# An interaction network (CIN) kernel: the small product G in two row groups and two PSUM banks, and a ring of four banks in place of five

**Profile.** How to read it: one execution, slowest core, us unless ns; L and a number is a source line. 1 busy time by engine, 2 the same in 40 slices (tenths; PEclk the granted TensorE clock), 3 DMA queues, 4 the chain that set the end, 5 groups by cost and what they waited for, 6 DMA issues and landing times.

```text
span 1415.4 us, 26075 instructions
## 1 busy us (share of the span) xinstructions
PE 1330.7 (94%) x5628; PEld 986.0 (70%) x5628; DVE 1120.5 (79%) x2978; ACT 806.7 (57%) x2805; POOL 1005.0 (71%) x870
## 2 busy tenths in 40 slices
PE   1779999999999999999999999999999999999997
PEld 1456676777677776777677776777767777777776
DVE  3378898888888888888888888888888887766562
ACT  1356665566666655666565566665565655545461
POOL 7587877777777777777777778777777776643340
PEclk9999999999999999999999999999999999999999
DMA  5532222222212221222222222212222222120000
GB/s 171 180 73 66 63 66 67 52 59 61 59 45 61 66 66 47 64 59 53 51 63 66 58 53 66 59 44 57 65 67 54 56 64 54 40 64 2 3 2 1
DMA packets 132158, 83.72 MB, mean 59 GB/s; under 512 B 93871, under 2 KB 99247, under 8 KB 131776
## 3 DMA queue, kind: packets, MB, share of 16 engines
q1 hardware_dynamic: 121792, 79.89, 20.4%
q0 software_dynamic: 10240, 2.64, 2.3%
HBM read 75.91 MB, written 3.94 MB: 56 GB/s over the span
## 4 chain that ended last, share of the span: by engine, by line
PE 73%; POOL 8%; DVE 7%; issue 6%; ACT 3%; DMA 1%; SPq 1%; DVEq 1%; ACTq 0%; POOLq 0%
PE Y L689 16%; PE Y L690 16%; PE Y L691 16%; PE pX L598 13%; POOL acc L338 4%; DVE prod L384 4%; PE pG L610 3%; POOL rows L305 3%; PE pP L622 3%; DVE acc L420 3%; ACT scaled L532 3%; PE pP L667 1%; PE pG L622 1%; PE pG L586 1%; PE pP L662 1%
## 5 line engine op out<-in xcount | busy, mean ns | idle before, releaser
L532 ACT ACTIVATE scaled<-Y,eT 128x128 f32<-128x128 f32 x2560 | 729.4, 370 | 544.9 <-PE Y L691 528.8
L420 DVE SCALAR_TENSOR_TENSOR acc<-Y,eT,acc 128x128 f32<-128x128 f32 x2560 | 713.7, 342 | 214.3 <-PE Y L691 172.5
L689 PE MATMUL Y<-k1H,xH 128*128 128x512 f32 x1280 | 645.2, 504 | 4.2 <-DVE acc L420 2.7
L338 POOL TENSOR_TENSOR acc<-acc,scaled 128x512 f32<-128x512 f32 x384 | 506.6, 1319 | 156.8 <-ACT scaled L532 149.1
L691 PE MATMUL Y<-k1H,xL 128*128 128x512 f32 x1280 | 506.1, 395 | 0.0
L690 PE MATMUL Y<-k1L,xH 128*128 128x512 f32 x1280 | 506.1, 395 | 0.0
L305 POOL DMA_INDIRECT rows<-in_table,idx x300 | 298.1, 994 | 50.1 <-issue 23.6
L689 PEld LDWEIGHTS Y<-k1H,xH 128*128 128x128 f32 x1280 | 241.8, 189 | 101.7 <-DVE acc L420 31.6
L690 PEld LDWEIGHTS Y<-k1L,xH 128*128 128x128 f32 x1280 | 243.1, 190 | 92.5 <-issue 50.0
L334 POOL TENSOR_TENSOR acc<-scaled 128x512 f32<-128x512 f32 x128 | 165.8, 1295 | 163.3 <-ACT scaled L532 162.8
L691 PEld LDWEIGHTS Y<-k1H,xL 128*128 128x128 f32 x1280 | 240.7, 188 | 57.1
(11 more groups left out here) (56 smaller groups left out, 295.9 us busy)
## 6 DMA issues: line engine op xcount, KB each, us to landing
prod<-e SPq DMA_DIRECT2D x224, 240.0 KB
eRep<-e SPq DMA_DIRECT2D x32, 240.0 KB
rows<-in_table,idx POOLq DMA_INDIRECT x300
eBlk<-eT SPq DMA_DIRECT2D x256, 10.0 KB
e<-rows SPq DMA_DIRECT2D x192, 20.0 KB
G<-in_k SPq DMA_DIRECT2D x1, 2560.0 KB, 11.2
mixed<-e SPq DMA_DIRECT2D x32, 80.0 KB
k<-in_k SPq DMA_DIRECT2D x1, 2560.0 KB
```

Source lines behind the costliest of these rows:

```text
L338: pool.tensor_tensor(total, total, scaled[:, i, :], ALU.add).then_inc(add_done, 1)
L420: dve.scalar_tensor_tensor(total, Y[s % RING][:, q * H:(q + 1) * H], eT[:, g % 2, c, m:m + 1], total, ALU.mult, ALU.add).then_inc(stt_done, 1)
L532: o = act.activation(scaled[:, a, q * H:(q + 1) * H], Y[s % RING][:, q * H:(q + 1) * H], ACT.Copy, scale=eT[:, g % 2, c, m:m + 1])
L689: pe.matmul(y_, xH[:, half, x], k1H[:, w], start=True, stop=False)
```

**Old kernel.**

- time, median of 3 runs: 1427.83 us
- time of the profiled execution: 1417.3 us
- its span: 1415.4 us
- PE busy: 1330.7 us (94%)
- DVE busy: 1120.5 us (79%)
- POOL busy: 1005.0 us (71%)
- ACT busy: 806.7 us (57%)
- granted clock of PE: 0.995
- share of PE in the chain that ended last: 73%

**Computes.**

```
# e: (1024, 40, 16) fp32, rows gathered from 40 tables by ids; k0, k1, k2: (128, h, 40)
x = e
for k in (k0, k1, k2):
    x = einsum('bhd,bmd,ohm->bod', x, e, k)     # h = 40, 128, 128
    outputs.append(sum(x, axis=-1))             # z1, z2, z3: (1024, 128)
h = concatenate([z1, z2, z3, dense_ctx], axis=1)      # (1024, 400)
h = maximum(h @ W_top1 + b_top1, 0)             # 512
h = maximum(h @ W_top2 + b_top2, 0)             # 256
y = h @ W_top3                                  # (1024, 1)
```

**Modification.** G of a chunk was one product over 128 rows with 328 columns in one bank. Now samples 0 to 3 of the chunk (rows 0 to 63) and samples 4 to 7 (rows 64 to 127) are two products over 64 rows with 164 columns each, in two banks. As e in G is block-diagonal, the two halves have no column in common. ACT copies G in two activations. The transposes of `prep` and the last z3 use the first of the two banks. PSUM has eight banks, so the ring of results has four in place of five, and the waits for its places are written anew: a bank now waits for the engine of its own kind, four banks back, where it waited for the other engine, five banks back.

```
-RING = 5
+RING = 4
...
-        pP, pX1, pG = bank("pP"), bank("pX1"), bank("pG")
-        PREP_COL = GCOLS
+        pP, pX1 = bank("pP"), bank("pX1")
+
+        HALF_B, HALF_COLS = CHUNK_B // 2, GCOLS // 2
+        pG = [bank("pG0"), bank("pG1")]
+        PREP_COL = HALF_COLS
...
             def copy_G(K, T, t):
                 act.wait_ge(g_ps, K + 1)
-                dst = G[:, bass.ds(T % 2, 1), :, t * CHUNK_B:(t + 1) * CHUNK_B]
-                act.activation(dst.rearrange("h one m b -> h (one m) b"),
-                               pG[:, 0:GCOLS].rearrange("h (b m) -> h m b", m=GM),
-                               ACT.Copy).then_inc(g_copied, 1)
+                for r in range(2):
+                    b = t * CHUNK_B + r * HALF_B
+                    dst = G[:, bass.ds(T % 2, 1), :, b:b + HALF_B]
+                    a = act.activation(dst.rearrange("h one m b -> h (one m) b"),
+                                       pG[r][:, 0:HALF_COLS].rearrange("h (b m) -> h m b", m=GM),
+                                       ACT.Copy)
+                a.then_inc(g_copied, 1)
...
-                pe.matmul(pG[:, 0:GCOLS], x2[:, t % 2, :],
-                          eBlk[:, g % 2, c, :, :].rearrange("n b m -> n (b m)"), start=True,
-                          stop=True).then_inc(g_ps, 1)
+                for r in range(2):
+                    n, b = slice(64 * r, 64 * r + 64), slice(r * HALF_B, (r + 1) * HALF_B)
+                    a = pe.matmul(pG[r][:, 0:HALF_COLS], x2[n, t % 2, :],
+                                  eBlk[n, g % 2, c, b, :].rearrange("n b m -> n (b m)"),
+                                  start=True, stop=True)
+                a.then_inc(g_ps, 1)
...
-            def wait_act_bank(K, a):
-                if due(ABANKS * K + a + 1):
-                    pe.wait_ge(act_done, ABANKS * K + a + 1)
-
-            def wait_dve_bank(K, d):
-                if due(STTS * K + BANK_M * (d + 1)):
-                    pe.wait_ge(stt_done, STTS * K + BANK_M * (d + 1))
+            def wait_act_banks(n):
+                if due(n):
+                    pe.wait_ge(act_done, n)
+
+            def wait_dve_banks(n):
+                if due(n):
+                    pe.wait_ge(stt_done, BANK_M * n)
...
                     if i % 2 == 0:
                         if s == 0:
                             pe.wait_ge(xL_ready, S + 1)
-                        if start and c == 0:
-                            pass
-                        elif start and c == 1 and i < RING:
-                            wait_act_bank(K - 1, i // 2)
-                        elif i < RING:
-                            wait_dve_bank(K - 2, (i + RING) // 2)
-                        else:
-                            wait_dve_bank(K - 1, (i - RING) // 2)
+                        wait_act_banks(ABANKS * K + i // 2 + 1 - RING // 2)
                         bank(s, g % 2, c, i // 2).then_inc(y_act, 1)
-                    elif not (start and c == 0):
-                        if i < RING:
-                            wait_act_bank(K - 1, (i + RING) // 2)
-                        else:
-                            wait_act_bank(K, (i - RING) // 2)
+                    elif not (zero and g == 0 and c == 0):
+                        wait_dve_banks(DBANKS * (K - 1) + i // 2 + 1 - RING // 2)
```

**Forecast.** PE was taken to bound the kernel, busy for 94% of the span and carrying 73% of the chain that ended last. The sum was 1427.8 - 5 (G) + 10 (ring) = 1433 us, range 1405 to 1463.

**After the run.** Slower: a run takes 1.0% more time than it did.

The changed kernel takes 1439.78 us (median of 10 runs, 1432.22 to 1444.11) against 1425.51 us: a ratio of 1.0101, 95% interval 1.0082 to 1.0119, that is 14.3 us slower. The forecast was 1433 us with a range of 1405 to 1463. One of the ten executions of the kernel before took 2687.81 us; without it the median is 1424.57 us.

The account below looks back on a forecast made before the run.

Parts of the forecast that it names:

- only neighbours in different row groups run together, 0.41 us: New G on PE: only the first product's second matmul overlaps the second's first, 0.41 us, saving 18 us at most.
- 0.137 us for each matmul: New G on PE: four loads and four matmuls of half the columns, about 0.137 us each; whole G held PE 0.55 us.
- G saves 5 us: G on PE's chain: weight loads lose most of the overlap, each G saves 0 to 0.1 us, say 5 us in all.
- strongest rival: Row groups on PE: each way in and out exposes a load, 33 us more, 1470 us; slower by over 2% given 0.16.
- other rival: G on PE: both products wholly side by side, 0.27 us, all on the path, 1393 us; faster by over 2% given 0.08.
- the ring costs 10 us: Ring of four banks: PE needs DVE's fold one bank, 0.70 us, earlier; put at 10 us.
- the cover where a product follows: Ring steps with a product: mostly covered, as PE waits for it anyway (50.8 us), then spends 0.86 us on it.
- the bare places: Banks behind a G that waited for DVE's sum: not covered against the earlier need for folds; 10 us put on this.
- the copy on ACT costs nothing: Copy of G on ACT: from 0.46 to two of about 0.32 us, on an engine with slack; adds nothing.

**Why the prediction was right in its range and wrong in its terms.**

**The main cause is the row groups.** With G split and the ring of four, undoing the row groups alone took the ratio from 1.0101 to 1.0027 (two products by columns over all rows), or to 1.0037 (one whole product, still two copies); with a single copy the row groups made 1.0069 of 0.999. That is 9 to 11 us beside the 14.3 measured, each difference with an uncertainty of some 3 us. A G in row groups takes 0.68 us of PE, whole 0.55 us. PE's weight load ahead of G waited 0.37 us (46.3 us in 126 places) and the one behind it 0.18 us, where loads otherwise run beneath the matmul before them; with two products over all 128 rows these waits were 0.05 and 0 us in the median. The Trainium skill, "TensorEngine Tiling (Array Packing)", section Key Properties, says that changing the tiling mode drains TensorE. The trace agrees with it.

**Step "only neighbours in different row groups run together, 0.41 us": wrong.** Each fp32 product is two loads and two matmuls, and the prediction let only the second of the one product overlap the first of the other. But the four loads, 186 ns each, fit into 0.30 us: the products went side by side, which by the prediction's own 0.137 us for each matmul is 2 x 0.137 = 0.27 us of streaming in place of 0.55. So the whole gain was there. The same page of the Trainium skill, in the same section, says that different tiles load and multiply in parallel. The trace agrees with that too.

**Step "G saves 5 us": wrong in sign.** The gain of 0.27 us was more than spent on draining and on loads in the open, which the prediction had only as its strongest rival, at 0.26 us on top of 0.55, while its other rival was full overlap. Each rival was half of what happened: full overlap and exposed loads, 0.68 us together, 0.13 us more than before. A price of this kind stood in the profile of the kernel before: the `prep` transposes, over 40 rows, had their first weight load wait 0.36 us for "issue":

```profile
719.41 0.29 PEld L586 LDWEIGHTS pG<-ident,mixed 40*128 40x128 f32 x2 [0.36 <-issue]
```

It was not read. 128 x 0.13 = 17 us is not what it cost, for part was given back: a group of four G grew by 0.25 us, not 0.52 (40.92 us from product to product with G whole, 41.17 us in row groups, both with four banks). Three of the four G shift PE by 0.12 us each. Behind the fourth, the next bank waits for DVE's fold with G whole (it starts 0.73 to 0.78 us after G began, in row groups 0.52 to 0.55), and that wait shrinks. 32 x 0.25 = 8 us. The rest of the 9 to 11 us was not taken apart. Where the changed kernel is one side of the comparison, it has more falls of the clock (0.986 against 0.9885 and 0.989 in the median); between the two kernels with one copy both have 0.992, and there the profiled executions lie only 7.3 us apart.

**Step "the ring costs 10 us": wrong.** The prediction put 10 us on PE needing DVE's folds one bank earlier. The ring of four with G whole measured 0.999 (0.9974 to 1.0006). The waits for folds did not grow (31.6 before, 27.1 us), those for DVE's products fell from 50.8 to 32.4 us and for its sum from 13.3 to 3.3 us, and waits for ACT of 31.3 us took their place: 96.0 us in all before, 94.1 us with four banks. The prediction saw the cover where a product follows, but then priced the bare places as pure addition; here the waits moved and did not add up.

**Step "the copy on ACT costs nothing": wrong.** With G whole and the ring of four, a second copy alone raised the ratio from 0.999 to 1.0037; with the row groups kept, taking it away lowered 1.0101 to 1.0069. That is 4.5 to 6.7 us. Not by its 0.2 us of work: ACT had slack. With the second copy ACT stops a second time behind the loop's branch, for 1.5 to 1.9 us after a single activation of the new tile, and PE waits 2.2 to 2.8 us for it at five branches in place of 1.4 to 1.8 us. And the longer wait comes with falls of PE's clock from 2.4 to 1.2 GHz: at 8 of 15 such branches in three kernels (4 of 5 in the changed one), and at none of 10 with the shorter wait (both with four banks). What each of the two costs is seen in the time from a product in one tile of the loop to the same product in the next (in brackets how many of the five such times):

| kernel | tiles without a fall, mean us | tiles with a fall, us |
|---|---|---|
| before, ring of five | 162.66 (5) | none |
| ring of four, G whole, one copy | 162.78 (5) | none |
| ring of four, G whole, two copies | 163.11 (3) | 164.28, 164.38 |
| ring of four, row groups, one copy | 163.81 (5) | none |
| ring of four, row groups, two copies, filler | 164.20 (5) | none |
| the changed kernel | 164.17 (1) | 165.56 to 166.17 (4) |

The second copy adds 0.3 to 0.4 us to a tile without a fall, under 2 us for the five, though PE's wait at the branch grew by 0.8 us: the rest was taken back elsewhere in the tile. A fall adds 1.2 to 2.0 us, so in the changed kernel its four falls at branches were the greater part of the second copy's price. Row groups add 1.0 to 1.1 us to a tile, with one copy or two, which is the 0.25 us for each of its four groups. With 2.06 us of idle filler put into PE's wait the falls at branches were gone and the ratio was 1.0068 in place of 1.0101. In the changed kernel the fall came 0.0 to 1.9 us after PE had begun to work again, in the other two kernels with the longer wait from 0.3 us before to 0.1 us after. The Trainium skill, "TensorE: Matmul & The Clock Gate", section HAM oscillation, tells that TensorE is throttled again over a long wait and that the next work then starts at the lower clock. The trace agrees in that falls come with waits, but in the changed kernel up to 1.9 us of work behind the wait ran at the full clock first.

**In sum:** row groups 9 to 11 us, the second copy 4.5 to 6.7 us, the ring -1 us, against 14.3 us measured. The two profiled executions lie further apart, 1437.9 against 1415.4 us of span, 22.5 us: 8 us for the groups of G and, as an estimate, 7 x 1.8 = 12.6 us for falls of the clock, of which the profiled one of the kernel before has none in mid-run (clock 0.995), while its executions timed beside the experiments had 0.986 to 0.994. The total of 1433 us came within 7 us of 1439.8 by luck: a cost put on the ring stood where the cost of the row groups belonged.

How much of the cost is clock can be estimated from the executions themselves. Within each kernel time goes with the mean granted clock, about 1 us for 0.001. Read off a straight line through each kernel's executions at a clock of 0.990, the kernel before takes 1422 us, with the ring of four alone 1422, with the second copy added 1424.5, with the row groups but one copy 1432, and changed 1435.5 us. At an equal clock, then, the row groups cost 10 to 11 us and the second copy 2 to 4; the lower clock of the changed kernel, 0.986 against 0.989 in the median, is some 3 us more.

Open: why ACT stops at just that place behind the branch. Only the copies' number was varied, not the place of the code. With a ring of five, 110 of the 128 G in row groups and two copies (in a kernel that does not add up most of z3's products and copies the first half of G twice), the kernel took only 4.7 us more than before (2.7 to 6.7), where 0.25 us for each four G would be 7 us. Its tiles without a fall did take 1.1 us more than before, 163.75 against 162.66 us, so the price of a G is the same there. Its clock was higher than that of the kernel before, 0.9905 against 0.989 in the median, which by the line above is 1 to 2 us and is the likely difference. At its branches PE waited 1.2 to 1.3 us for DVE's sum, so the second copy's stop was hidden.

**What to carry to other kernels.**

A small product in row groups between full-array matmuls pays for the way in and the way out, here some 0.4 us for a gain of 0.27. Several such products in a row would share one way in and out; that was not tried here. Look first for a short-row matmul in the old profile, whose load may already show the price. One instruction more on an engine with slack can still move where that engine stops at a loop's branch: read the waits at the branch in the new trace. And a ring with one place fewer can cost nothing, though one kind of its waits grows: add up all waits of the bounding engine before and after, not the one kind that comes earlier. A single profiled execution can also be a lucky one: compare its clock with that of the executions beside it before counting falls.

**What the runs showed of the hardware.**

- fp32 products in two row groups, each two loads and two matmuls, ran side by side: four loads of 0.186 us in 0.30 us. Going in held the first load back by 0.36 us and coming out by 0.18 us.
- Two products of 164 columns over 128 rows in place of one of 328 cost PE nothing that counts: 0.56 against 0.55 us.
- Waits of PE of 2.2 to 2.8 us, in a run in which it is busy 94% of the time, came with the lower clock at 8 of 15 branches; waits of 1.4 to 1.8 us at none of 10. The length of the wait does not tell it alone: with five banks and waits of 1.2 to 1.3 us one of five branches had a fall, in the kernel with row groups, and none before. A fall lasted 3.4 us in the rows and cost a tile 1.2 to 2.0 us.
- At a loop's branch ACT and DVE stopped for 2.3 to 2.8 us with nothing to wait for that the profile shows; one activation more in each chunk split ACT's stop in two, with a later end.
